# A gated cross-attention block: work moved out of the change from attention to feed-forward, and identity turns on TensorE

**Profile.** One profiled execution on the slowest core, in us unless ns is written; L12 is line 12 of the kernel. 1 busy time (PEld: TensorE's weight loads), 2 busy tenths in 40 slices (PEclk: granted clock), 3 DMA queues, 4 the chain that ended last, 5 costly groups with the idle time before them and its releaser, 6 DMA issues.

```text
span 435.9 us, 6029 instructions; the slowest of 8 cores (431.4 to 435.9 us)
## 1 busy us (share of the span) xinstructions
PE 406.0 (93%) x2150; PEld 149.3 (34%) x2150; DVE 350.0 (80%) x682; ACT 211.7 (49%) x369; POOL 246.0 (56%) x127
## 2 busy tenths in 40 slices
PE   1989999999989999999999999999838999999996
PEld 0444343343332222222222222222323545555553
DVE  2567898899889889888888887767479879889872
ACT  4365333744258667766676767899700101101110
POOL 1074386999757989989899798986902001000000
PEclk9999999999999999999999999999968999999999
DMA  7979999989977600600023000460000000000000
GB/s 212 309 180 259 236 147 302 332 252 314 323 245 175 207 2 1 194 0 2 1 77 118 2 0 2 97 195 0 25 0 2 2 0 24 2 0 26 0 26 24
DMA packets 25422, 46.98 MB, mean 108 GB/s; under 512 B 4256, under 2 KB 14128, under 8 KB 25136
## 3 DMA queue, kind: packets, MB, share of 16 engines
q1 hardware_dynamic: 20784, 29.81, 26.0%
q0 software_dynamic: 4608, 16.78, 12.1%
HBM read 29.11 MB, written 9.44 MB: 88 GB/s over the span
## 4 chain that ended last, share of the span: by engine, by line
PE 68%; DVE 11%; SPq 8%; DMA 6%; ACT 4%; issue 2%; POOL 1%; ACTq 0%; DVEq 0%
PE banks L1049 13%; PE banks L1036 13%; PE banks L145 8%; PE banks L1012 8%; SPq L324 8%; PE banks L146 7%; PE banks L147 7%; DMA arena<-in_w 4%; PE banks L1055 3%; DVE banks L519 2%; DVE maxima L935 2%; PE banks L646 2%; PE banks L1425 2%; PE banks L628 2%; DMA arena<-in_ctxT 2%
## 5 line engine op out<-in xcount | busy, mean ns | idle before, releaser
L903 ACT ACTIVATE arena<-banks 128x512 f32<-128x512 f32 x256 | 134.6, 601 | 45.5 <-PE banks L1036 44.1
L935 DVE TENSOR_REDUCE maxima<-banks 128x1 f32<-128x512 f32 x144 | 93.4, 686 | 18.3 <-PE banks L1012 17.3
L1036 PE MATMUL banks<-Q_stack,K_stack 98*128 98x512 f16 x256 | 84.3, 382 | 1.8 <-DMA Q_stack<-shift 1.6
L519 DVE CUSTOM_DVE_ANT_0 banks<-banks,arena 128x512 f32<-128x512 f32 x112 | 74.0, 724 | 5.9 <-PE banks L677 5.8
L1049 PE MATMUL banks<-arena,V 128*32 128x512 f32 x512 | 69.0, 604 | 0.6 <-ACT arena L889 0.6
L854 POOL TENSOR_TENSOR arena<-arena 128x1536 f32<-128x1536 f32 (+1 forms) x16 | 50.8, 3177 | 18.5 <-ACT arena L903 18.5
L1012 PE MATMUL banks<-K_stack,Q_stack 97*128 97x512 f16 x144 | 55.1, 383 | 1.6 <-DVE maxima L935 0.6
L953 DVE TENSOR_TENSOR banks<-banks,arena 128x512 f32<-128x512 f32 (+1 forms) x59 | 48.3, 818 | 9.9 <-ACT arena L903 9.6
L1036 PEld LDWEIGHTS banks<-Q_stack,K_stack 98*128 98x128 f16 x256 | 22.6, 97 | 90.2 <-ACT arena L903 71.3
L859 POOL TENSOR_TENSOR arena<-arena 128x1536 f32<-128x1536 f32 (+1 forms) x16 | 50.9, 3181 | 2.3
L864 POOL TENSOR_TENSOR arena<-arena 128x1536 f32<-128x1536 f32 (+1 forms) x15 | 48.5, 3235 | 2.2
(11 more groups left out here) (137 smaller groups left out, 544.3 us busy)
## 6 DMA issues: line engine op xcount, KB each, us to landing
arena<-in_w POOLq DMA_DIRECT2D x16, 512.0 KB, 10.4
w_spilled<-arena POOLq DMA_DIRECT2D x16, 512.0 KB, 8.6
K_stack<-w_spilled SPq DMA_DIRECT2D x6, 1024.0 KB, 9.1
arena<-in_ctxT SPq DMA_DIRECT2D x8, 512.0 KB, 7.3
K_stack<-arena SPq DMA_DIRECT2D x32, 128.0 KB, 7.0
K_stack<-V SPq DMA_DIRECT2D x16, 128.0 KB, 6.9
arena<-w_spilled SPq DMA_DIRECT2D x2, 1024.0 KB, 13.7
arena<-in_WkT SPq DMA_DIRECT2D x2, 512.0 KB, 5.6
```

What stands on the lines that cost most here:

```text
L519: dve.tensor_tensor_reduce(out=bank, in0=bank, in1=mask_b[:, c * N:(c + 1) * N], scale=1.0, scalar=LOWEST, op0=ALU.add, op1=ALU.max, accum ...
L903: act.activation(probs[u % 2, jj][:, h, :], banks[:, score_bank(SCORES * u + q), :], ACT.Exp).then_inc(exp_done, 1)
L935: dve.tensor_reduce(maxima[:, g, column:column + 1], bank, AX_X, ALU.max).then_inc(slot_free, 1)
L1036: pe.matmul(banks[:, score_bank(n), :], K[0:ROWS, h, j // ST, g, j % ST * P:(j % ST + 1) * P], Q[0:ROWS, g, h, :], start=True, stop=True). ...
```

**Timings so far.**

- time, median of 3 runs: 441.17 us (439.83 to 441.84)
- time of the profiled execution: 437.68 us
- its span, slowest core: 435.9 us
- TensorE busy: 406.0 us (93%)
- VectorE busy: 350.0 us (80%)
- ScalarE busy: 211.7 us (49%)
- GpSimd busy: 246.0 us (56%)
- DMA by slices of 10.9 us, tenths, first 14: 7 9 7 9 9 9 9 9 8 9 9 7 7 6
- TensorE busy, slices 29 to 33, tenths: 9 8 3 8 9
- granted TensorE clock, slices 30 to 33, tenths: 9 6 8 9

**Reference program.**

```python
def layer(x, ctx, mask, g_xattn, g_ffn):
    x = x + tanh(g_xattn) * attention(layernorm(x), ctx, ctx, mask)   # 16 heads of 32, 512 wide
    return x + tanh(g_ffn) * ffn(layernorm(x))

def ffn(x):                       # 512 -> 32 blocks of 64 -> 512
    lr = x @ m1                                       # the controller, 512 -> 64
    quant_mask = argmax(einsum('bl,lxy->bxy', lr, m2) + mb, axis=-1)
    w = w1p[j, quant_mask]; mid = einsum('ai,aji->aj', x, w)   # one of 64 in each block
    v = w2p[j, quant_mask]
    return einsum('aj,aij->ai', relu(mid), v) + b2
```

**Patch.** At the start, ScalarE does a root ahead of everything, takes the first norm's root before the tiles leave, and splits the query weight between the tiles; TensorE turns the identity 34 times into a bank that isn't used yet. In attention, the splits of the controller's weights `m1` and `m2`, and the constants, move from GpSimd and ScalarE behind attention's end to VectorE, ScalarE and GpSimd within it. In the change to feed-forward, the four denominators are turned and inverted as one, the second row tile's residual and norm go between the first items, as with the other tiles, GpSimd's addition of the bias waits for a tile's first product with the second weight, TensorE turns the identity 28 times behind the first heads, and only half of the first item's middle product comes before its logits.

```diff
 # scalar, projection
+        root_table()                       # Sqrt of ident[:, 0:1], once ident is ready
         for half in range(2):
             split("k", [half])
             split("c0", [half])
+        norm_root(act, 0, small, sqrt_done, ln_step)
...
-            if (kind, c, at) == ("K", 0, 0):
-                norm_root(act, 0, small, sqrt_done, ln_step)
-            if (kind, c, at) == ("K", 0, GROUPS - 1):
-                split("q")
+            if (kind, c) == ("K", 0) and at < 2:
+                split("q", [at])
 # tensor, projection
+        pe.wait_ge(ident_ready, 1)
+        for n in range(START_TURNS):       # 34
+            pe.transpose(banks[:, RING, 0:P], ident[:], ident[:])
         first_keys()
 # gpsimd, attention
-        pool.wait_ge(exp_done, SCORES * UNITS)
...
-        pool.tensor_tensor(m2_1[rows], by_n(m2_f), by_n(m2_2), ALU.subtract).then_inc(m2_ready, 1)
...
-        pool.tensor_tensor(m1_l[:], m1_f[:], m1_h[:], ALU.subtract).then_inc(m1_ready, 1)
+            if quad == RESIDUAL_AT[0] - 2:
+                pool.wait_ge(m1_hi, 1)
+                pool.tensor_tensor(m1_l[:], m1_f[:], m1_h[:], ALU.subtract).then_inc(m1_ready, 1)
 # scalar, attention
-        act.activation(m2_1[0:DL], ..., ACT.Copy).then_inc(m2_ready, 1)      # behind the last exp
-        act.activation(m1_h[:], m1_f[:], ACT.Copy).then_inc(m1_hi, 1)
+            if u == 2:
+                act.activation(m1_h[:], m1_f[:], ACT.Copy).then_inc(m1_hi, 1)
 # vector, attention; HI_AT from UNITS - 4 to UNITS - 5
             if u == HI_AT:
                 dve.tensor_copy(m2_2[DL:2 * DL, :], m2_f[DL:2 * DL, :]).then_inc(m2_hi, 1)
+                dve.tensor_copy(m2_1[0:DL]..., m2_f[0:DL, :]).then_inc(m2_ready, 1)
+            if u > HI_AT and u <= HI_AT + 2:
+                dve.tensor_tensor(m2_1[DL:2 * DL]...[:, cols], m2_f[DL:2 * DL, cols],
+                                  m2_2[DL:2 * DL, cols], ALU.subtract).then_inc(m2_ready, 1)
+            if u == UNITS - 1:
+                dve.memset(lr_l[:], 1.0).then_inc(ones_ready, 1)              # GpSimd's before
+                dve.memset(goes_on[:], 1.0).then_inc(ones_ready, 1)
 # gpsimd, feed-forward
         for s in range(ST):
+            pool.wait_ge(w2_done, QT * s + 1)
             pool.wait_ge(ln_step, LN_STEPS * (s + 1))
             pool.tensor_tensor(x1[:, s, :], x1[:, s, :], b2_g[:], ALU.add).then_inc(biased, 1)
 # vector, feed-forward
-        denominators(0)
+        denominators()                     # all four row tiles, 64 columns
         residual(0)
         norm(0)
         xT_lo(0)
-        for s in range(1, ST):
-            denominators(s)
-        residual(1)
...
         lr_lo(0)
-        norm(1)
...
-                if q == 0 and s > 0:
+                if q == 0:
                     residual(s + 1)
-                if q == 1 and s > 0:
+                if q == 1:
                     norm(s + 1)
 # tensor, feed-forward
-        turn_den(0)
+        turn_den()
         turn_heads(0)
-        for s in range(1, ST):
-            turn_den(s)
-        turn_heads(1)
+        for n in range(TURNS):             # 28
+            pe.transpose(banks[:, Y_BANK, 0:P], ident[:], ident[:])
         turn_rows(0)
 # tensor, item 0
-                first()
-                pe.wait_ge(m2_ready, 2)
+                first(range(HALF))
+                pe.wait_ge(m2_ready, 3)
...
-            if u > 0:
-                first()
+            first(range(HALF, KT) if u == 0 else range(KT))
```

More of the change, by code:

```diff
@@ L221, in project @@
     small = sb("small", [P, 5, ST], F32)
+    warm = sb("warm", [P, 1], F32)
     loaded = [[sem(f"loaded{i}{h}") for h in range(2)] for i in range(STAGES)]
@@ L255, in project @@
     ROW_DMAS = 2 + GROUPS
-    SET_AT, LOWEST = 1, -3.0e38
+    SET_AT, LOWEST, START_TURNS = 1, -3.0e38, 34
     def wait_loaded(eng, name, half):
@@ L415, in scalar, with root_table @@
     def scalar(act):
+        def root_table():
+            act.wait_ge(ident_ready, 1)
+            act.activation(warm[:], ident[:, 0:1], ACT.Sqrt)
         def split(name, halves=range(2)):
@@ L700, in attend @@
 def attend(nc, ctx, arena, before, ident, banks, x, bv, stacks, V, maxima, neg_max, shift, shift_loaded, w_spilled, spill_stored,
-           x_f, heads, den, gate, w1_h, w1_l, w2_h, w2_l, m1, m2, mb, m1_f, m1_h, m1_l, m2_f, m2_1, m2_2, m1_ready, m2_ready, bias_ready):
+           x_f, heads, den, gate, w1_h, w1_l, w2_h, w2_l, m1, m2, mb, m1_f, m1_h, m1_l, m2_f, m2_1, m2_2, lr_l, goes_on, m1_ready, m2_ready, bias_ready):
     K, Q = stacks
@@ L729, in attend @@
     TURN_AT = HG
-    ZERO_AT, HI_AT = UNITS - 7, UNITS - 4
+    ZERO_AT, HI_AT = UNITS - 7, UNITS - 5
     RESIDUAL_AT = (3, 5, 7, 9)
@@ L761, in attend @@
     mb_h = sb("mb_h", [P, 2, DFF // P], F16)
-    warm = sb("warm", [P, 1], F32)
+    warm = sb("a_warm", [P, 1], F32)
     m1_loaded = sem("m1_loaded")
@@ L770, in attend @@
     m2_hi = sem("m2_hi")
+    ones_ready = sem("ones_ready")
     zeros_ready = sem("selector_zeros")
@@ L827, in sync @@
         load_weight(w2_h, 0, 1, 2)
-        load_shift(3)
-        sp.wait_ge(exp_done, SCORES * PAIRS * (GROUPS - 1))
         for at in (0, DL):
             sp.dma_start(m2_f[at:at + DL, :], m2).then_inc(m2_loaded, 16)
+        load_shift(3)
         sp.wait_ge(m2_zeros, 1)
@@ L873, in gpsimd @@
                 pool.tensor_tensor(rows, rows, bv_f[:], ALU.add)
-        pool.wait_ge(exp_done, SCORES * UNITS)
[L876 to L880, removed]
-        pool.tensor_tensor(m2_1[rows], by_n(m2_f), by_n(m2_2), ALU.subtract).then_inc(m2_ready, 1)
-        pool.wait_ge(m1_hi, 1)
-        pool.wait_ge(m2_ready, 2)
-        pool.tensor_tensor(m1_l[:], m1_f[:], m1_h[:], ALU.subtract).then_inc(m1_ready, 1)
+            if quad == RESIDUAL_AT[0] - 2:
+                pool.wait_ge(m1_hi, 1)
+                pool.tensor_tensor(m1_l[:], m1_f[:], m1_h[:], ALU.subtract).then_inc(m1_ready, 1)
     def scalar(act):
@@ L913, in scalar @@
                 act.activation(mb_h[:, 0, :], mb_f[:], ACT.Copy).then_inc(mb_hi, 1)
-        act.wait_ge(m2_loaded, 16 * 2)
-        act.activation(m2_1[0:DL], m2_f[0:DL, :].rearrange("p (q n) -> p q n", n=N), ACT.Copy).then_inc(m2_ready, 1)
-        act.wait_ge(m1_loaded, 16 * 2)
-        act.activation(m1_h[:], m1_f[:], ACT.Copy).then_inc(m1_hi, 1)
+            if u == 2:
+                act.wait_ge(m1_loaded, 16 * 2)
+                act.activation(m1_h[:], m1_f[:], ACT.Copy).then_inc(m1_hi, 1)
         act.activation(warm[:], ident[:, 0:1], ACT.Sqrt)
@@ L987, in vector @@
                 dve.tensor_copy(m2_2[DL:2 * DL, :], m2_f[DL:2 * DL, :]).then_inc(m2_hi, 1)
+                dve.wait_ge(pool_summed, 3 * (RESIDUAL_AT[-1] + 1) + 1)
+                dve.tensor_copy(m2_1[0:DL].rearrange("p q n -> p (q n)"), m2_f[0:DL, :]).then_inc(m2_ready, 1)
+            if u > HI_AT and u <= HI_AT + 2:
+                dve.wait_ge(m2_hi, 1)
+                cols = slice((u - HI_AT - 1) * DFF // 2, (u - HI_AT) * DFF // 2)
+                dve.tensor_tensor(m2_1[DL:2 * DL].rearrange("p q n -> p (q n)")[:, cols], m2_f[DL:2 * DL, cols],
+                                  m2_2[DL:2 * DL, cols], ALU.subtract).then_inc(m2_ready, 1)
+            if u == UNITS - 1:
+                dve.wait_ge(m2_ready, 3)
+                dve.memset(lr_l[:], 1.0).then_inc(ones_ready, 1)
+                dve.memset(goes_on[:], 1.0).then_inc(ones_ready, 1)
+                dve.wait_ge(ones_ready, 2)
+                dve.memset(goes_on[:].rearrange("p (g d) -> p g d", d=D2)[:, :, 0:1], 0.0).then_inc(ones_ready, 1)
         add(UNITS - 1, 0)
@@ L1091, in attend, with ffn @@
         "den_done": den_done, "sums": QUADS + 1, "den_copied": den_copied, "o_copied": o_copied, "w_loaded": w_loaded,
-        "pv_done": pv_done, "values": 2 * UNITS, "pool_summed": pool_summed, "pool_sums": 3 * QUADS - 1, "sum_copied": sum_copied})
-def ffn(nc, ctx, arena, before, ident, banks, stacks, V, x_f, heads, den, gate, m1_h, m1_l, m2_1, m2_2, m1_ready, m2_ready, bias_ready, b2,
-        w1_h, w1_l, w2_h, w2_l, out):
+        "pv_done": pv_done, "values": 2 * UNITS, "pool_summed": pool_summed, "pool_sums": 3 * QUADS - 1, "sum_copied": sum_copied,
+        "ones_ready": ones_ready})
+def ffn(nc, ctx, arena, before, ident, banks, stacks, V, x_f, heads, den, gate, m1_h, m1_l, m2_1, m2_2, lr_l, goes_on, m1_ready, m2_ready, bias_ready,
+        b2, w1_h, w1_l, w2_h, w2_l, out):
     QT = DFF // N
@@ L1107, in ffn @@
     PREP_BANK, Y_BANK = 7, 6
-    DEN_BANK = [0, 1, 3, 5]
-    HEADS_BANK = [PREP_BANK, 4] + [PREP_BANK] * (ST - 2)
+    DEN_BANK, TURNS = 5, 28
     def sb(name, shape, dt):
@@ L1125, in ffn @@
     lr_h = carve(arena, AT_PROBS[0, 0], (N,), F16)
-    lr_l = carve(arena, AT_PROBS[0, 0] + 1024, (N,), F16)
     peak = sb("peak", [P, 2, GB], F32)
-    goes_on = carve(arena, AT_PROBS[0, 0] + 2048, (N,), F32)
     is_peak = carve(arena, AT_PROBS[0, 1], (2, N), F32)
@@ L1142, in ffn @@
```

(63 more changed lines are left out.)

**After the run.** Slower: a run takes 1.5% more time than it did.

The changed kernel took 447.59 us (median of 4 runs, 447.08 to 448.9) against 441.3 us of the kernel before: a ratio of 1.0146, 95% interval 1.0124 to 1.0168. It is slower by 6.3 us, where 6 us less was forecast.

A forecast was written before the change was run, and what follows sets the result against it. The prediction took TensorE to bound the kernel in attention and the feed-forward items. Its terms, 2 us at the start and 4 in the change to feed-forward, took 6 us off 441.17: 435.2 us, 431.5 to 439.3 8 times in 10.

The forecast's parts named there:

- VectorE's added copies in attention fit in its idle time: Attention: the copies added to VectorE were to fit its idle time there; no term in the sum.
- Of 6 to 7 us I keep 4: Change to feed-forward: 6 to 7 us of gains, kept as 4 because VectorE owes the second tile some 4 us.
- 1.8 us from the scaling: Change to feed-forward: scaling 16 columns, 2.00 us beside GpSimd's subtract, 0.23 us without it; 1.8 us come back.
- a stall at the second turn back: Between items: VectorE owes the second tile some 4 us, so TensorE stalls, perhaps with its clock falling again.
- 2 us arriving: Kernel's start: 24 products from 8.03 to about 5.3 us plus the earlier root, 2.5 us, of which 2 arrive.
- The way to the other side: Strongest way to end slower: VectorE limits the items, splits delay attention's end, DMA swallows the start: 444 us; slower 0.05.
- DMA swallowing the start: Projection: its DMA row, nearly full for most of it, swallows the start's gain; part of the 444 us case.

**Why the prediction was wrong.**

It said 435.2 us, 6 us faster; the kernel became 6.3 us slower (447.59 against 441.3). The main cause: the change put operations into VectorE's list ahead of those that other engines wait for, twice. The first are the splits of the controller's second weight in attention's last units: taken out of the changed kernel without the turns at the start, they gave back 6.4 us (446.06 to 439.68). The second are the second row tile's residual and norm between the first items: put back ahead of the items, in the changed kernel without turns and splits and with a later split of the first weight, they gave back 4.5 us (447.86 to 443.36; 4.3 us on the four cores with the higher clock). The turns at the start are a third loss. In the measured kernel it was the smallest, 2.0 us at the first exponential of the mean core, of 12.1 us that its stretches lost against the kernel before. On a chip of the experiments the turns cost more than either of the others, 13.6 us; but without them the changed kernel had its full clock in the projection there and was still 2.2% slower than before (446.06 against 435.74).

Step by step:

- **"VectorE's added copies in attention fit in its idle time": the step that failed first, a term put at nothing.** The kernel before has VectorE busy for 15.2 us between 280 and 300 us, so 4.8 us in 20 were free. The copy and the two subtracts took 3.27, 3.15 and 3.19 us, 9.6 us in three neighbouring units. About 1.1 us of each is its own work. For the rest it stood behind GpSimd: on all 8 cores each of the three ended 1.08 to 1.09 us after the end of the GpSimd addition that was running when it began. At the start of the kernel, where GpSimd was idle, a subtract of a tile twice as large (128x1024) took 1.23 us. The trace of the kernel before shows the same, with a copy of VectorE's of the same size that was there already: 3.39 us, ending 1.08 to 1.09 us after GpSimd's addition on every core. The Trainium skill, "SBUF — State Buffer", section "Who interferes with whom", says that a VectorE instruction with two inputs in SBUF contends with a GpSimd instruction that reads SBUF, and that the ports they share are an exclusive lock; the two subtracts agree with that. No run took GpSimd's additions away. What followed: an exponential waited 1.80 us for VectorE's addition on the slowest core, the copy of the sums ended 3.7 us after the last exponential as a mean and not 0.6, and ScalarE's copy of the denominators, attention's last step, began 6.8 us after it and not 4.2. And there was little to gain: with the splits behind attention, as before, those 4.2 us are only 0.2 more than the 4.0 with no splits at all. No run put the splits back there.
- **A wait left out.** ScalarE's split of the controller's first weight was put behind the third unit, where on some cores its load had not landed: 2.0 us of wait on the slowest core, 3.8 us in a run without turns and splits. There four cores took 182.4 to 186.5 us for attention; with that split moved six units on, on another chip, all 8 took 179.8 to 180.3 us.
- **"Of 6 to 7 us I keep 4" in the change to feed-forward.** Two gains were forecast: 1.8 us from the scaling, and about 4 us from a TensorE that is kept busy and does half of a product later. They brought 0.8 and 2.4 us. The scaling did fall from 2.00 to 0.25 us; but the four denominators, turned and inverted as one, are inverted 0.7 us later and in 0.56 and not 0.26 us, so the first rows are turned 7.6 us after the copy of the denominators and not 8.4. TensorE's wait before them fell from 5.8 to 2.4 us mostly because 3.2 us of turns lie in it. From the first rows to the first peak, VectorE's first step on logits, it takes 6.6 us and not 9.0. Against these 3.1 us stands the debt. It was seen, some 4 us of VectorE's time for the second tile and a stall at the second turn back (3.22 us, as forecast), but only 2 to 3 us were taken off for it. It cost 4.5 us: from the first peak to the end 107.1 us and not 102.5. And moving the tile behind gained only 0.4 us: with it ahead the first peak came 14.51 us after the copy of the denominators as a mean, with it behind 14.15. VectorE does that work while it would wait for the first logits.
- **"2 us arriving" from the start.** The mechanism was right, 24 products in 5.35 us and not 8.03 on the slowest core, and so was the size where the clock lasted: with turns and ScalarE's new order, and without the splits, the four cores at a granted clock of 1.00 reached their first exponential at 123.8 us as a mean, where the kernel before has 126.2. Without the turns it came at 124.4, so they are worth 0.6 us of the 2.4. What the sum had left out is the granted clock: with the turns it fell in the projection, to 0.92 as a mean of the slowest core from 30 to 130 us, and the mean core of the measured kernel reached its first exponential 2.0 us later than before. The turns alone, put into the kernel before, took it from 435.74 to 453.25 us, with four to six cores at 0.81.
- **The way to the other side** that was named, 444 us, had its first two parts right in kind, VectorE as the limit in the items and the splits holding up attention's end. Its third, DMA swallowing the start, was the clock instead. Slower was given 5 in 100, and neither of the two parts was priced.

With the turns, the splits and the wait gone and the second tile ahead, the kernel took 443.36 us against 447.64 of the kernel before on that chip, and on the four cores with the higher clock 428.6 against 432.6 us as a mean. So the rest of the change (ScalarE's order at the start, the denominators as one, the 28 turns, the half product) comes out some 4 us ahead, in a kernel that leaves out the splits' work. These parts were not taken out one by one.

Left open: why turns of 6 us at the start change the clock for 100 us and more behind them. The runs show that they do, on the chip where the kernel before had a mean clock of 0.98 to 0.99 on all cores: none of 15 runs without turns had a core under a mean clock of 0.97, all 10 with them (the kernel before with turns, and the change without the splits) had between two and six cores at or under 0.93. On another chip four cores had 0.83 from 20 to 130 us without turns too, so the turns aren't the only way there.

**What to carry to other kernels.**

An operation moved to an engine "with idle time" costs what its place in that engine's list costs: take its duration from a row in which the other engines do what they will do there, and look for the next operation in that list that someone waits for. Work that an engine can do inside a wait is free there and dear behind it; move it out only when the wait itself goes. A wait that shrinks because filler was put into it has gained nothing: measure from the last real operation to the next. And a change that makes all cores' TensorE quicker must be checked on the granted clock of every core, over the whole span, not in the stretch that it mends.

**What the runs showed that was not expected.**

- A third level of the granted clock, 0.81: six cores of eight from 20 to about 170 us in the kernel before with 34 turns put ahead of it. There TensorE was busy for 40.0 of 40 us at either level; it made 178 matmuls at 0.81 where cores at 1.00 made 204. In the changed kernel the granted clock came and went, between 0.81 and 1.00 by stretches of 10 us.
- The pattern goes by pairs of cores and not by dies alone: in the same profile cores 4 and 5 had 1.00 while cores 6 and 7 had 0.81.
- Chips differ: the same kernel before had a mean clock of 0.98 to 0.99 on all cores in its profile and in seven runs on one chip (435.7 us), and of 0.94 to 0.95 on cores 0 to 3 in seven runs on another (447.6 us).
- VectorE's split of 64x1024 elements took 3.15 us beside GpSimd's additions and ended 1.08 us after the one that it had met, while its addition of 128x1024 elements into a bank took 1.23 us in the same units.
